# Two-layer Mamba network on one core: three chunk additions as one accumulating transfer, and a ninth GpSimd read-out in 32

## The chip, the cores and the metric
The kernel runs on one core of a Trainium2 chip. The metric is device time in microseconds (us), lower is better. A core has five engines with queues of their own: PE (TensorE), DVE (VectorE), ACT (ScalarE), POOL (GpSimd) and SP (SyncE, which here only issues DMAs), and 16 DMA engines that all of them share.

## The reference
Four layers over x of 8 sequences of 512 rows of 256: Mamba, a top-1 mixture of 8 experts, Mamba, and a butterfly network, each with a residual and a normalisation around it. The change lies in the two Mamba layers, whose heart is

```python
u = silu(conv(x) + conv_b)
delta = softplus(dt_low @ dt_proj_w.T + dt_proj_b)        # per position and channel
dA  = exp(delta[..., None] * A)                           # A: 512 channels x 16 states
dBu = delta[..., None] * B_var[:, :, None, :] * u[..., None]
h = dA * h + dBu                                          # scan over 512 positions
y = sum_n h[n] * C[n] + u * D
out = (y * silu(z)) @ out_proj_w.T
```

## The kernel before
A Mamba layer is eight batches (one sequence of 512 positions each), so there are 16 batches in two layers of eight; the text counts them g = 0 to 15. A batch's 512 channels are four chunks c = 0 to 3 of 128 partitions. The 16 states of a channel are spread over partitions and time, so that a batch is 32 equal **steps** s = 0 to 31 of 128 partitions x 1024 elements: chunk s // 8, pair of states j = s // 4 % 2, and a quarter of the chunk's channels s % 4. Chunk c is used in steps 8c to 8c + 7. All engines walk the same list of steps, each from a program written out by hand:

- **ACT** writes the decays exp(delta x A) of a step into one half of the PSUM buffer `ring` (`decays`, L838 and L840). The buffer has two halves, so the decays of step s wait for step s - 2 to be read out.
- **POOL** makes `dbu` = du_rep x B rows of a step (`input_terms`, L594) into one of `DBU` = 6 buffers, so it may be up to six steps ahead.
- **DVE** runs the scan (L1455), then the **read-out** `prod` = state x C rows (L1465). In a step with s % 4 = 1 (`by_pool`) the scan writes over `dbu` in place of `ring`, and POOL does the read-out (`read_out`, L606) five steps later in its own list. That is 8 of 32 steps.
- **PE** sums the products over states once per four steps (`state_sum`, L1182 and L1186; for steps 4n to 4n + 3 in its step 4n + 5), and between these makes everything for the next batch: transposes, input projection (L1101), convolution (L1112, at steps 8, 9, 13 and 14), the small projections (L1119, L1128), gate (L1140), output projection (L1159). `ACT_AT`, `PE_AT`, `DVE_AT` and `POOL_AT` give the steps at which each engine does its share of that work.

Softplus of the next batch is Relu and log(1 + exp(-|x|)): ACT puts the first into `delta` and the second into `du` (ln in step 23, L807, all four chunks at once). The sum of the two, and `du` = delta x u, are the work of `input_chunk`: a POOL addition (L561) and a POOL multiplication (L564) of 128 x 512, for chunk 0 of the next batch in step 28, and for chunks 1, 2 and 3 in steps 1, 8 and 15 of that batch:

```python
POOL_AT = dict(delta=(28, 1, 8, 15), norm=31, gather=5, expert=21)
```

In the first batch of a layer DVE does all of this instead (L1544 and L1548).

**SP** takes each chunk's `delta` and `du` through DRAM, to spread it over partitions: two stores of 256 KB (`store_chunk`, L375), a wait until both have landed, then eight loads of 256 KB (`spread_chunk`, L386). SP works through its list in order. Around a batch's start (`batch_inputs`) it holds: B rows for j = 0 (L368), store and spread of chunk 0, B rows for j = 1, the C rows for j = 0 after the last read-out of steps up to 27 of the batch before, the C rows for j = 1 after all its read-outs, and only behind these store and spread of chunk 1. The two waits ahead of the C rows name both engines' read-outs:

```python
last = STEPS * g - (PAIRS - j - 1) * Q - 1
sp.wait_ge(prod_made, dve_reads(last))
sp.wait_ge(pool_prod, pool_reads(last))
```

In batches 9 to 11 the tail of the expert layer is worked in as well: four gathers on POOL in step 5 (L672), four additions and statistics on DVE in step 15, a small chain of POOL instructions in step 21.

Of the kernel before, what the change touches and what calls it, by code (L numbers as in the profile page):

```python
# [5 lines left out]
ALU = mybir.AluOpType  # L6
# [10 lines left out]
def build(nc, hbm, out):  # L17
    P = 128
    B, L, D = hbm["L0_x"].shape
    DI, DCONV = hbm["L0_conv_w"].shape  # L20
    N = hbm["L0_A_log"].shape[1]
    C = DI // P
# [16 lines left out]
    Q, DL = 4, 32  # L39
# [3 lines left out]
    with ctx:  # L43
# [3 lines left out]
        def sem(name):  # L47
            return ctx.enter_context(nc.semaphore(name))
# [41 lines left out]
        STEPS = GROUPS * Q  # L90
        DBU = 6
        PRODS = 2 * Q
        POOL_READ = (1,)
        SUM_LAG = 2
        with ExitStack() as own:
            def sb1(name, shape, dt=FP32):
# [5 lines left out]
            delta = sb1("delta", [P, C, L])  # L102
            du = sb1("du", [P, C, L])
# [92 lines left out]
        dt_ps, dt_sb, sp_exp, ln_ready = sem("dt_ps"), sem("dt_sb"), sem("sp_exp"), sem("ln_ready")  # L196
        ln_first = sem("ln_first")
        delta_ready, du_ready = sem("delta_ready"), sem("du_ready")
        dd_stored = [sem(f"dd_stored{c}") for c in range(C)]
        rep_loaded = [sem("rep_loaded0"), sem("rep_loaded1")]  # L200
        stack_made = sem("stack_made")
# [87 lines left out]
            return xT[:, f - 4, :] if f < 6 else g_cols[:, f - 6, :]  # L289

        def by_pool(t):
            return t % Q in POOL_READ

        def conv_count(g, c):

# [229 lines left out]
        def _(pool):  # L525
# [30 lines left out]

            def input_chunk(g, c):

                pool.wait_ge(ln_ready, g + 1)
                pool.wait_ge(u_ready, g + 1)  # L560
                nc.gpsimd.tensor_tensor(out=delta[:, c, :], in0=delta[:, c, :], in1=du[:, c, :],  # L561
                                        op=ALU.add).then_inc(delta_ready, 1)
                pool.wait_ge(delta_ready, C * g + c + 1)
                nc.gpsimd.tensor_tensor(out=du[:, c, :], in0=delta[:, c, :], in1=half(u, g)[:, c, :],  # L564
                                        op=ALU.mult).then_inc(du_ready, 1)

# [465 lines left out]
        def _(pe):  # L1032
# [45 lines left out]
            def first_spread(g):  # L1078

                lay = g // B  # L1080
                for i in range(Q):
                    for k, t in enumerate((delta, du)):
                        if i == 0:
                            pe.wait_ge((delta_ready, du_ready)[k], C * g + 1)
                        elif i == 1:
                            pe.wait_ge(dt_sb, C * (g + 1))
                        else:
                            pe.wait_ge((delta_copied, du_copied)[k], Q * lay + i - 1)
                        for q in range(Q):
                            m = nc.tensor.matmul(spread_bank(i, k)[DL * q:DL * (q + 1), :], ident[:, DL * i:DL * (i + 1)],  # L1090
                                                 t[:, 0, :], start=True, stop=True, tile_position=(0, DL * q))
                        m.then_inc(rep_ps, 1)
                for n in (delta_copied, du_copied):
                    pe.wait_ge(n, Q * (lay + 1) - 1)
# [353 lines left out]
        def _(dve):  # L1448
# [79 lines left out]
            def mamba(lay):  # L1528
                g = lay * B
# [9 lines left out]
                for c in range(C):  # L1539
                    if c < C - 1:  # L1540
                        dve.wait_ge(ln_first, (C - 1) * lay + c + 1)
                    else:
                        dve.wait_ge(ln_ready, g + 1)
                    nc.vector.tensor_tensor(out=delta[:, c, :], in0=delta[:, c, :], in1=du[:, c, :],  # L1544
                                            op=ALU.add).then_inc(delta_ready, 1)
                    dve.wait_ge(delta_ready, C * g + c + 1)
                    dve.wait_ge(u_ready, g + 1)
                    nc.vector.tensor_tensor(out=du[:, c, :], in0=delta[:, c, :], in1=half(u, g)[:, c, :],  # L1548
                                            op=ALU.mult).then_inc(du_ready, 1)
# [268 lines left out]
```

## Time and profile before

| | |
|---|---|
| median of 3 runs | 2539.61 us (2536.28 to 2543.37) |
| the profiled execution | 2541.2 us, its span 2539.5 us |
| granted TensorE clock | 0.846 of full speed |
| busy share of the span | PE 73%, DVE 74%, ACT 53%, POOL 74% |
| Mamba, first layer | about 50 to 930 us of the span |
| expert layer | about 930 to 1400 us |
| Mamba, second layer | about 1400 to 2320 us |
| butterfly layer | from about 2330 us |

The page gives the span in 40 slices of 63.5 us. In the two Mamba stretches DVE and POOL both read 9, nine tenths or more of every slice, ACT 5 to 7 and PE 6 to 8; the DMA engines read 4 to 6. A span is the time from the first to the last instruction; in a row of a timeline the first two numbers are start and duration in us, a number after x counts merged instructions, and brackets hold the idle time just before, with what ended it.

### The profile page before, as it was taken

The page shows a single profiled execution, that of the slowest core. Times are in us where ns is not written, and L with a number is a line of the kernel's source. Part 1 is how long each engine was busy: PE and PEld are TensorE (multiplying, and loading weights), DVE is VectorE, ACT ScalarE, POOL GpSimd, SP SyncE. Part 2 cuts the span into 40 slices and gives each one's busy share as a digit, 9 for nine tenths or more (in the row PEclk, how much of TensorE's full clock was granted, in tenths as well). Part 3 has the DMA queues.
Part 4 walks back from the last instruction along what each step waited for, and adds up shares of the span by engine and source line. Part 5 has one row for each costly group of instructions (what it writes and reads, how often), then busy time and mean ns, then how long its engine had stood idle before and what let it go on. Part 6 is the DMA issues. An engine that isn't in the chain of part 4 may idle for free. (4 is left out here: it accounts for less than half of the span.)

```text
span 2539.5 us, 27948 instructions
## 1 busy us (share of the span) xinstructions
PE 1854.3 (73%) x8792; PEld 913.5 (36%) x8792; DVE 1870.9 (74%) x1456; ACT 1339.7 (53%) x2479; POOL 1875.3 (74%) x1018
## 2 busy tenths in 40 slices
PE   6756767686686551999996756676867767686998
PEld 2212222232222231888883211222222222243665
DVE  4999999999999963000034999999999999996222
ACT  5756666675766520222233565656667566673232
POOL 3999999999999936890003889999999999992000
PEclk9888978888887665999998878787788879797999
DMA  6663545536454425886543446355363545540000
GB/s 178 171 158 95 129 102 118 130 88 141 109 133 107 94 61 182 286 284 201 186 151 99 117 95 141 85 125 124 85 146 94 127 101 134 125 112 33 34 33 25
DMA packets 193233, 313.38 MB, mean 123 GB/s; under 512 B 32065, under 2 KB 83649, under 8 KB 190802
## 3 DMA queue, kind: packets, MB, share of 16 engines
q1 hardware_dynamic: 186866, 284.56, 43.8%
q0 software_dynamic: 6240, 27.27, 3.0%
q8 instruction: 62, 1.02, 0.2%
q14 instruction: 65, 0.53, 0.1%
HBM read 251.99 MB, written 56.10 MB: 121 GB/s over the span
## 5 line engine op out<-in xcount | busy, mean ns | idle before, releaser
L594 POOL TENSOR_TENSOR dbu<-du_rep,rows_bc 128x1024 f32<-128x1024 f32 x512 | 1193.6, 2358 | 97.2 <-DVE du_rep L1509 45.4
L1455 DVE TENSOR_TENSOR_SCAN ring<-ring,dbu 128x1024 f32<-128x1024 f32 x384 | 876.2, 2282 | 19.7 <-ACT ring L840 19.7
L840 ACT ACTIVATE ring<-delta_rep,a_neg 128x512 f32<-128x512 f32 (+1 forms) x1024 | 658.4, 675 | 0.8
L1465 DVE TENSOR_TENSOR prod<-ring,rows_bc 128x1024 f32<-128x1024 f32 x384 | 470.0, 1224 | 13.2
L1186 PE MATMUL y<-prod,stack 128*32 128x512 f32 x2048 | 325.9, 767 | 105.6 <-POOL prod L606 78.4
L838 ACT ACTIVATE ring<-zero_col 128x1 f32<-128x1 f32 x512 | 87.5, 171 | 571.4 <-DVE prod L1465 523.4
L606 POOL TENSOR_TENSOR prod<-dbu,rows_bc 128x1024 f32<-128x1024 f32 x128 | 301.8, 2358 | 23.5 <-DVE dbu L1455 23.3
L1455 DVE TENSOR_TENSOR_SCAN dbu<-ring,dbu 128x1024 f32<-128x1024 f32 x128 | 291.8, 2280 | 31.8 <-ACT ring L840 31.8
L1182 PE MATMUL y<-u,skip 32*32 32x512 f32 x512 | 107.5, 924 | 233.8 <-DVE prod L1465 202.8
L1662 DVE TENSOR_TENSOR yt<-pj,b 128x512 f32<-128x512 f32 x23 | 15.9, 691 | 329.4 <-PE pj L1350 329.4
L1112 PE MATMUL pj<-xs,taps 32*32 32x509 f32 (+3 forms) x1792 | 200.3, 589 | 13.4 <-ACT xs L772 13.3
L1140 PE MATMUL pj<-xT,w_in 128*128 128x512 f32 x256 | 149.8, 740 | 73.8 <-ACT x L849 55.3
L1186 PEld LDWEIGHTS y<-prod,stack 128*32 128x32 f32 x2048 | 65.5, 131 | 359.9 <-issue 320.7
L672 POOL DMA_INDIRECT yg<-y_sorted,dest x32 | 31.9, 997 | 217.4 <-DMA y_sorted<-yt 208.8
L549 POOL TENSOR_SCALAR ve<-mv 128x4 f32<-128x4 f32 x32 | 7.3, 227 | 240.1 <-DVE mv L1745 171.7
L1350 PE MATMUL pj<-w,hid 128*128 128x256 f32 x736 | 162.7, 379 | 0.0
L1350 PEld LDWEIGHTS pj<-w,hid 128*128 128x128 f32 x736 | 138.2, 190 | 17.8
L1128 PE MATMUL pj<-xd_row,w_dt 16*128 16x512 f32 (+1 forms) x112 | 86.3, 911 | 66.1 <-ACT delta L798 45.3
L962 ACT ACTIVATE hid<-ring,b 128x256 f32<-128x256 f32 x92 | 38.6, 470 | 167.9 <-PE ring L1337 167.9
L1159 PE MATMUL pj<-w_out,yz 128*128 128x256 f32 x512 | 122.4, 383 | 0.0
L1140 PEld LDWEIGHTS pj<-xT,w_in 128*128 128x128 f32 x256 | 58.1, 239 | 173.3 <-issue 139.4
L1101 PE MATMUL pj<-xT,w_in 128*128 128x512 f32 x224 | 103.9, 607 | 19.0 <-ACT xT L736 19.0
(217 smaller groups left out, 2553.4 us busy)
## 6 DMA issues: line engine op xcount, KB each, us to landing
delta_rep<-chunk_scratch SPq DMA_DIRECT2D x248, 256.0 KB, 4.7
du_rep<-chunk_scratch SPq DMA_DIRECT2D x248, 256.0 KB, 7.6
w<-in_W SPq DMA_DIRECT2D x46, 1024.0 KB, 5.7
rows_bc<-xdbl_scratch SPq DMA_DIRECT2D x256, 128.0 KB, 3.0
chunk_scratch<-delta SPq DMA_DIRECT2D x62, 256.0 KB, 2.1
chunk_scratch<-du SPq DMA_DIRECT2D x62, 256.0 KB, 2.3
bf_w<-in_up_w POOLq DMA_DIRECT2D x7, 1024.0 KB, 7.5
bf_w<-in_down_w POOLq DMA_DIRECT2D x7, 1024.0 KB, 8.0
```

Source lines behind the costliest of these rows:

```text
L594: nc.gpsimd.tensor_tensor(out=dbu[:, t % DBU, :, :], in0=du_rep[:, c % 2, i:i + 1, :].broadcast_to([P, 2, L]), in1=rows_bc[:, 0, 2 * j:2 * ...
L606: nc.gpsimd.tensor_tensor(out=prod[:, t % PRODS, :, :], in0=dbu[:, t % DBU, :, :], in1=rows_bc[:, 1, 2 * j:2 * j + 2, :], op=ALU.mult).the ...
L840: a = nc.scalar.activation(ring[:, s % 2, i, i:L], delta_rep[:, c % 2, q, i:L], ACT.Exp, scale=a_neg[:, c, q, 2 * j + i:2 * j + i + 1])
L1101: i = nc.tensor.matmul(pj[:, c % 2, :], w_in[:, k, c * P:(c + 1) * P], xT[:, k, :], start=(k == 0), stop=(k == K - 1))
L1112: i = nc.tensor.matmul(pj[rows, c % 2, k:L], taps[rows, c, PAD - k, :], xs[rows, c % 2, 0:L - k], start=(k == 0), stop=(k == PAD), tile_po ...
L1140: i = nc.tensor.matmul(pj[:, c % 2, :], w_in[:, k, DI + c * P:DI + (c + 1) * P], xT[:, k, :], start=(k == 0), stop=(k == K - 1))
L1159: m = nc.tensor.matmul(bank, half(yz, g)[:, c, i * P:(i + 1) * P], w_out[:, c, :], start=False, stop=(c == C - 1))
L1182: nc.tensor.matmul(y[rows, c % 2, :], skip[rows, c, :], half(u, g)[rows, c, :], start=True, stop=False, tile_position=(DL * q, DL * q))
L1186: m = nc.tensor.matmul(y[DL * q:DL * (q + 1), c % 2, :], stack[:, :], prod[:, (Q * n + q) % PRODS, i, :], start=False, stop=(j == PAIRS - ...
L1350: m = nc.tensor.matmul(banks[6 + s][:, r * D:(r + 1) * D], hid[:, f, r * P:(r + 1) * P], w2[:, s, f, :], start=(f == 0), stop=(f == FB - 1))
L1455: nc.vector.tensor_tensor_scan(out=term if by_pool(t) else decay, data0=decay, data1=term, initial=0.0, op0=ALU.mult, op1=ALU.add).then_in ...
L1465: nc.vector.tensor_tensor(out=prod[:, s % PRODS, :, :], in0=ring[:, s % 2, :, :], in1=rows_bc[:, 1, 2 * j:2 * j + 2, :], op=ALU.mult).then ...
```

## The change
Two things. In the 14 batches that are not first in a layer, POOL issues in step 28, before its addition for chunk 0, one DMA that adds `du` to `delta` for chunks 1 to 3 (768 KB, SBUF to SBUF); the three additions in steps 1, 8 and 15 are gone, and the multiplications there wait for the DMA's semaphore `delta_joined`. And in every batch step 27 joins the steps whose read-out is POOL's, so POOL reads out 9 of 32 and DVE 23. The counts of `delta_ready` on PE and DVE follow.

```diff
-        POOL_READ = (1,)
+        POOL_READ, POOL_READ_TOO = (1,), (27,)
...
+        delta_joined = sem("delta_joined")
...
         def by_pool(t):
-            return t % Q in POOL_READ
+            return t % Q in POOL_READ or t % STEPS in POOL_READ_TOO
...
             def input_chunk(g, c):
 
-                pool.wait_ge(ln_ready, g + 1)
-                pool.wait_ge(u_ready, g + 1)
-                nc.gpsimd.tensor_tensor(out=delta[:, c, :], in0=delta[:, c, :], in1=du[:, c, :],
-                                        op=ALU.add).then_inc(delta_ready, 1)
-                pool.wait_ge(delta_ready, C * g + c + 1)
+                if c == 0:
+                    pool.wait_ge(ln_ready, g + 1)
+                    pool.wait_ge(u_ready, g + 1)
+                    pool.dma_start(delta[:, 1:C, :], du[:, 1:C, :], accum_op=ALU.add).then_inc(delta_joined, 16)
+                    nc.gpsimd.tensor_tensor(out=delta[:, 0, :], in0=delta[:, 0, :], in1=du[:, 0, :],
+                                            op=ALU.add).then_inc(delta_ready, 1)
+                    pool.wait_ge(delta_ready, C * (g // B + 1) + g - g // B)
+                else:
+                    pool.wait_ge(delta_joined, 16 * (g - g // B))
                 nc.gpsimd.tensor_tensor(out=du[:, c, :], in0=delta[:, c, :], in1=half(u, g)[:, c, :],
                                         op=ALU.mult).then_inc(du_ready, 1)
...
-                            pe.wait_ge((delta_ready, du_ready)[k], C * g + 1)
+                            pe.wait_ge((delta_ready, du_ready)[k], ((C + B - 1) * lay, C * g)[k] + 1)
...
-                    dve.wait_ge(delta_ready, C * g + c + 1)
+                    dve.wait_ge(delta_ready, (C + B - 1) * lay + c + 1)
```

POOL's order before, from step 28 of a batch to step 2 of the next one (`ve` to `shift` are the small normalisation chain of step 31; the wait of each row in brackets):

```order
68 L561 TENSOR_TENSOR delta<-delta,du 128x512 [waits u_ready,ln_ready]
69 L564 TENSOR_TENSOR du<-delta,u 128x512 [waits delta_ready]
70 L594 TENSOR_TENSOR dbu<-du_rep,rows_bc 128x1024 [waits scan_done,rep_loaded1] x3
71 L606 TENSOR_TENSOR prod<-dbu,rows_bc 128x1024 [waits y_summed,scan_done]
72 L594 TENSOR_TENSOR dbu<-du_rep,rows_bc 128x1024 [waits pool_prod,rep_loaded1]
73 L549 TENSOR_SCALAR ve<-mv 128x4 [waits var_ready]
...
77 L594 TENSOR_TENSOR dbu<-du_rep,rows_bc 128x1024 [waits scan_done,rep_loaded0,b_rows_loaded0]
78 L561 TENSOR_TENSOR delta<-delta,du 128x512 [waits u_ready,ln_ready]
79 L564 TENSOR_TENSOR du<-delta,u 128x512 [waits delta_ready]
80 L594 TENSOR_TENSOR dbu<-du_rep,rows_bc 128x1024 [waits scan_done,rep_loaded0,b_rows_loaded0] x2
81 L606 TENSOR_TENSOR prod<-dbu,rows_bc 128x1024 [waits y_summed,scan_done]
```

The same stretch of the changed kernel:

```order
68 L563 DMA delta<-du 128x1536 [waits u_ready,ln_ready]
69 L564 TENSOR_TENSOR delta<-delta,du 128x512
70 L569 TENSOR_TENSOR du<-delta,u 128x512 [waits delta_ready]
71 L599 TENSOR_TENSOR dbu<-du_rep,rows_bc 128x1024 [waits scan_done,rep_loaded1] x3
72 L611 TENSOR_TENSOR prod<-dbu,rows_bc 128x1024 [waits y_summed,scan_done]
73 L599 TENSOR_TENSOR dbu<-du_rep,rows_bc 128x1024 [waits pool_prod,rep_loaded1]
...
78 L599 TENSOR_TENSOR dbu<-du_rep,rows_bc 128x1024 [waits scan_done,rep_loaded0,b_rows_loaded0]
79 L611 TENSOR_TENSOR prod<-dbu,rows_bc 128x1024 [waits y_summed,scan_done]
80 L569 TENSOR_TENSOR du<-delta,u 128x512 [waits delta_joined]
81 L599 TENSOR_TENSOR dbu<-du_rep,rows_bc 128x1024 [waits pool_prod,rep_loaded0,b_rows_loaded0]
82 L599 TENSOR_TENSOR dbu<-du_rep,rows_bc 128x1024 [waits scan_done,rep_loaded0,b_rows_loaded0]
83 L611 TENSOR_TENSOR prod<-dbu,rows_bc 128x1024 [waits y_summed,scan_done]
```

The issue of the DMA now stands ahead of chunk 0's addition and multiplication. Between the first `dbu` of the next batch and the read-out of step 29, which is the last of POOL's of a batch, a read-out of 128 x 1024 (step 27's) has come in and an addition of 128 x 512 has gone.

DVE before, from the statistics in step 26 through step 28 (L1455 is the scan):

```order
127 L1514 BN_STATS stats<-pj 128x6 x4
128 L1518 BN_AGGR mv<-stats 128x2 x4
129 L1455 SCALAR_TENSOR_TENSOR ring<-ring,dbu 128x1024
130 L1465 TENSOR_TENSOR prod<-ring,rows_bc 128x1024
131 L1472 TENSOR_TENSOR yz<-y,yz 128x512
132 L1455 SCALAR_TENSOR_TENSOR ring<-ring,dbu 128x1024
133 L1465 TENSOR_TENSOR prod<-ring,rows_bc 128x1024
```

and in the changed kernel:

```order
126 L1519 BN_STATS stats<-pj 128x6 x4
127 L1523 BN_AGGR mv<-stats 128x2 x4
128 L1460 SCALAR_TENSOR_TENSOR dbu<-ring,dbu 128x1024
129 L1477 TENSOR_TENSOR yz<-y,yz 128x512
130 L1460 SCALAR_TENSOR_TENSOR ring<-ring,dbu 128x1024
131 L1470 TENSOR_TENSOR prod<-ring,rows_bc 128x1024
```

The scan of step 27 writes into `dbu`, and the read-out behind it is gone from DVE.

## Rows read from the trace of the kernel before

**Rows 1.** Page, head.
```profile
span 2539.5 us, 27948 instructions
```
**Rows 2.** Timeline of DVE: the scan of step 28 in batches 0, 6, 11, 14.
```profile
145.06 2.29 DVE L1455 TENSOR_TENSOR_SCAN ring<-ring,dbu 128x1024 f32<-128x1024 f32 x1
...
799.23 2.29 DVE L1455 TENSOR_TENSOR_SCAN ring<-ring,dbu 128x1024 f32<-128x1024 f32 x1
...
1864.21 2.29 DVE L1455 TENSOR_TENSOR_SCAN ring<-ring,dbu 128x1024 f32<-128x1024 f32 x1
...
2191.50 2.29 DVE L1455 TENSOR_TENSOR_SCAN ring<-ring,dbu 128x1024 f32<-128x1024 f32 x1
```
**Rows 3.** Timeline of DVE, batch 12: scans of steps 28 to 30, read-out of 31.
```profile
1973.07 2.29 DVE L1455 TENSOR_TENSOR_SCAN ring<-ring,dbu 128x1024 f32<-128x1024 f32 x1
...
1976.53 2.28 DVE L1455 TENSOR_TENSOR_SCAN dbu<-ring,dbu 128x1024 f32<-128x1024 f32 x1
1978.73 2.27 DVE L1455 TENSOR_TENSOR_SCAN ring<-ring,dbu 128x1024 f32<-128x1024 f32 x1
...
1984.50 1.22 DVE L1465 TENSOR_TENSOR prod<-ring,rows_bc 128x1024 f32<-128x1024 f32 x1
```
**Rows 4.** Timeline of POOL, from step 28 of batch 12 through batch 13.
```profile
1955.55 1.28 POOL L561 TENSOR_TENSOR delta<-delta,du 128x512 f32<-128x512 f32 x1 [0.35 <-ACT du L807]
...
1972.59 2.35 POOL L594 TENSOR_TENSOR dbu<-du_rep,rows_bc 128x1024 f32<-128x1024 f32 x1 [0.62 <-issue]
...
1982.08 2.35 POOL L606 TENSOR_TENSOR prod<-dbu,rows_bc 128x1024 f32<-128x1024 f32 x1
...
2004.03 6.97 POOL L594 TENSOR_TENSOR dbu<-du_rep,rows_bc 128x1024 f32<-128x1024 f32 x3 [2.73 <-DMA du_rep<-chunk_scratch]
...
2022.73 2.35 POOL L606 TENSOR_TENSOR prod<-dbu,rows_bc 128x1024 f32<-128x1024 f32 x1
...
2065.18 1.28 POOL L561 TENSOR_TENSOR delta<-delta,du 128x512 f32<-128x512 f32 x1
```
**Rows 5.** Timeline of SP (DMA issues), start of batch 13: C rows, spread of chunk 1.
```profile
1985.75 1.71 SPq L368 DMA_DIRECT2D rows_bc<-xdbl_scratch  x4
...
1992.28 1.74 SPq L386 DMA_DIRECT2D delta_rep<-chunk_scratch  x4
```
**Rows 6.** Timeline of PE: the sum behind step 9's read-out, batch 13, then 14.
```profile
2025.18 1.78 PE L1182 MATMUL y<-u,skip 32*32 32x512 f32 x8 [2.37 <-issue]
...
2134.27 1.06 PE L1182 MATMUL y<-u,skip 32*32 32x512 f32 x8 [1.90 <-DVE prod L1465]
```
**Rows 7.** Timelines of ACT and DVE, batch 13: ln of step 23, and the scan of step 17.
```profile
2063.12 1.92 ACT L807 ACTIVATE du<-du 128x2048 f32<-128x2048 f32 x1
...
2043.76 2.29 DVE L1455 TENSOR_TENSOR_SCAN dbu<-ring,dbu 128x1024 f32<-128x1024 f32 x1 [3.70 <-ACT ring L840]
```
**Rows 8.** POOL's DMA issues by line: duration ns min/median/max.
```profile
L713 POOL DMA_DIRECT2D bf_w<-in_up_w x7: 573/578/607, 1003.9 to 1053.3; - x7
...
L719 POOL DMA_DIRECT2D out<-x x8: 817/829/874, 2341.2 to 2535.2; - x8
```
**Rows 9.** Windows: busy us by engine, PEclk, DMA share, GB/s.
```profile
2025.20:2026.90 1.70, 1.70 (x9) 0.14 (x10) 1.67 (x2) 1.32 (x3) 1.62 (x2) 0.55 0.05 10
2134.30:2135.30 1.00, 1.00 (x12) 0.16 (x14) 1.00 (x1) 1.00 (x3) 1.00 (x1) 1.00 0.00 0
1955.40:1961.00 5.60, 5.60 (x34) 4.13 (x36) 4.53 (x4) 4.04 (x8) 5.37 (x4) 1.00 0.57 187
1961.00:1972.60 11.60, 0.86 (x9) 0.00 (x0) 11.50 (x15) 4.18 (x9) 10.49 (x9) 0.63 0.96 210
1006.00:1012.00 6.00, 5.06 (x14) 3.92 (x15) 0.00 (x0) 2.05 (x3) 2.35 (x1) 0.53 1.02 407
```
**Rows 10.** Timelines of POOL and DVE, batch 10: `dbu` and scan of step 15.
```profile
1688.87 2.36 POOL L594 TENSOR_TENSOR dbu<-du_rep,rows_bc 128x1024 f32<-128x1024 f32 x1
...
1691.45 2.29 DVE L1455 TENSOR_TENSOR_SCAN ring<-ring,dbu 128x1024 f32<-128x1024 f32 x1
```

## The prediction
> **What bounds the kernel now.** I read the page's slices first: in both Mamba stretches DVE and POOL are busy nine tenths of the time, so neither busy share says which of them sets the pace. So I took one scan, that of step 28, through the batches [rows 2]. From batch 0 to batch 6 it moves by 654.17 us in six batches, 109.03 each; from batch 11 to 14 by 327.29 us, 109.10 each. These nine batches, 1 to 6 and 12 to 14, I call ordinary.
>
> Then I asked what DVE waits for. In an ordinary batch it never waits for a `dbu`; it waits for ACT's decays, some 3 us ahead of step 17 and 1 us ahead of step 24, where ACT has the silu of the next batch and a softplus with their table loads in between. Batch 13 shows 3.70 us ahead of step 17 [rows 7], 0.7 more than usual, and it is the batch that tells where the next bound lies. Its time can be walked around a closed loop through POOL, SP, PE and ACT:
>
> - a) POOL's addition for chunk 0 starts at 1955.55, released by ACT's ln (0.35 us idle <-ACT). The first `dbu` of batch 13 starts at 1972.59: 17.04 us. It, too, waited (0.62, "issue"), for chunk 0 to come back through DRAM, as every ordinary batch shows there [rows 4].
> - b) POOL's read-out of step 29 ends at 1982.08 + 2.35 = 1984.43, DVE's of step 31 at 1984.50 + 1.22 = 1985.72, and SP, which waits for both, issues the C rows at 1985.75: 13.16 us after the `dbu` [rows 3, 4, 5].
> - c) C rows, stores of chunk 1 and their landing, first load of the spread at 1992.28: 6.53 us [rows 5].
> - d) Chunk 1 lands and POOL makes `dbu` of step 8 at 2004.03, after 2.73 us idle for this DMA: 11.75 us [rows 4].
> - e) POOL's read-out of step 9 ends at 2022.73 + 2.35 = 2025.08: 21.05 us [rows 4].
> - f) PE starts the sum over steps 8 to 11 at 2025.18, 0.1 us later; behind it in PE's queue stand two convolutions, behind these ACT's copy of their result, and in ACT's queue behind that the decays of steps 16 and 17. Scan 17 starts at 2043.76: 18.68 us [rows 6, 7].
> - g) From there ACT and DVE walk to the ln of step 23, which ends at 2065.04, and POOL's next addition would follow 0.08 later: 21.36 us [rows 7].
>
> The sum is 109.57 us, batch 13's own period. In the others DVE's walk (108.86 in seven of the nine) is the longer by up to 1.4 us. A loop without slack beside a DVE without slack: what matters is on which of them each edit falls.
>
> **The edits.** *Step 27's read-out leaves DVE.* A step with a read-out takes DVE 1976.53 - 1973.07 = 3.46 us, one without 1978.73 - 1976.53 = 2.20 [rows 3]. That is 1.26 us per batch, and DVE alone would walk a batch in 107.6.
>
> *It goes to POOL*, for 2.35 us and a gap after it, as in [rows 4]; it stands between the first `dbu` of a batch and the read-out of step 29. Against it stands the addition that leaves the same stretch, 1.28 plus its gap. POOL's part of b, 1984.43 - 1972.59 = 11.84, becomes about 12.81. And POOL, not DVE, now ends it: DVE's 1.29 us beyond POOL go.
>
> *The additions of steps 1, 8, 15* save 1.33 us each on POOL. Step 1's is counted. Step 8's lies under the wait for chunk 1 (2.73 idle behind it) and gives nothing. Step 15's lies behind the read-out of step 9, so outside a to f; POOL gets it back in steps that it is not waited for.
>
> *The DMA's issue* stands behind the ln and ahead of chunk 0's addition, multiplication and store, at the head of a. POOL's own issues take 0.58 us where each row is one long piece and 0.83 where it is four [rows 8]; I take 0.83, for 128 rows on both sides and two of them to read, with 0.5 to 1.1 as ends.
>
> *Its transfer* runs beside B rows, store and spread of chunk 0, all in a. 768 KB at the 407 GB/s of a stretch where POOL's own queue moves [rows 9] are 1.9 us of the DMA engines; if both operands count, 3.8. From 1955.4 to 1961 they are 57% busy, so 2.4 us are free, and from there to the first `dbu` 96% [rows 9]: what does not fit delays chunk 0. Between nothing and 1.4 us by this; I take 1.0, since the store of chunk 0 waits for its slowest engine. Its landing is needed at step 1, some 20 us later, and is hidden.
>
> Here the trace shows one queue's burst filling the engines to 96%. The Trainium skill (DMA: Bandwidth & Descriptors, "Rules for kernel authors") says that issuing from another engine adds no bandwidth, as all queues run on the same 16 engines. It speaks against moving an addition onto them. Its page Collectives: The Full Stack ("The bandwidth ceiling") has an adding transfer at half the rate for its two reads; by that alone the overflow is the 1.4, and the total 5 us longer than mine.
>
> **The sum.** Around the loop: 0.83 + 1.0 + (12.81 + 0.03 - 13.16 = -0.32) = +1.5 us. In the other ordinary batches DVE's slack of up to 1.4 hides some, but there is a second cost: in batch 13 PE had idled 2.37 us before the sum, and its eight skip matmuls took 1.78 us at a granted clock of 0.55; in batch 14, after 1.90 idle, 1.06 us at 1.00 [rows 6, 9]. The first is near the lower of the clock's two levels, 1.2 of 2.4 GHz. That is 0.72 us on eight of the 24 matmuls that read-out releases; for all 24 and what follows I estimate 1.6 in f. When POOL comes later, all will idle as batch 13 did. So I put 1.5 on all nine: +13.7 us.
>
> Batches 9 to 11: `dbu` of step 15 ends 0.22 us before its scan [rows 10], and no wait in a DMA shields it. POOL there: 0.83 + 1.0 + 2.45 - 3 x 1.33 = +0.3, less the 0.22: +0.1 us each, +0.3. Last, where no loop follows (both layers' last batch and the one before it) DVE's 1.26 comes through, four times: -5.0.
>
> 13.7 + 0.3 - 5.0 = +9.0 us. The profiled execution took 2541.2 us with a span of 2539.5 [rows 1], 1.6 above the median of the runs, so 2550.2 on its basis and **2549** against the median: 0.35% slower. A measurement of this kernel can tell about 0.3%, 7.6 us, from no change.
>
> **The rivals.**
>
> *DVE's walk decides (faster).* If scan 17 can start with f shorter, or transfer and issue fit into the idle time before the first `dbu`, the nine batches run at 107.6: with all 16 batches 16 x 1.26 = -20.2, 2519. For it: POOL's busy time falls by about 0.7 us per batch, and DVE never waits for `dbu`. Against it: the loop has slack in no ordinary batch beyond 1.4 us, and every new piece is at its head. It would need a period below 108.2, so issue and overflow together under 0.7. Chance 0.17.
>
> *PE stays warm (no change).* Then f is the 1.6 us shorter. But a loop without PE remains: from `dbu` of step 8 POOL works without a pause to its next chunk 0 addition, 2065.18 - 2004.03 = 61.15 us [rows 4], less 1.33 for step 15's. In batch 13 that is 18.87 + 12.84 + 6.53 + 11.75 + 59.82 = 109.8, +0.2 over now; with about 0.3 to 0.4 for the mean, +3 + 0.3 - 5 = -2: 2538. Chance 0.28, with the cases where overflow is near nothing.
>
> *The adding transfer is slow (much slower).* If the engines add at a third or quarter of the plain rate, 3 us of overflow reach the loop, 2 more than mine in twelve batches: +24, 2573. The point from which it hurts is 2.4 us of engine time. Chance 0.12.
>
> *It doesn't do what it says:* C rows for j = 0 now wait for POOL's late read-out of step 27, some 5 us later than DVE's; they are needed by DVE's first read-out, 1985.64 + 2.3, and PE's sum over steps 24 to 27 slips as much. I find 3 us and 1 us to spare, no cost. Included above.
>
> **How the numbers follow.** My forecast 0.43, the rivals as given. The forecast's own range, with issue and transfer between 1.1 and 2.9, is 2540 to 2562; no change and part of the slow case are taken in, and below only half of the fast one is left out: 2528 to 2566. Faster by over 0.3%: 0.19; within: 0.33; slower: 0.48.
>
> **What would show it.** Right: in ordinary batches POOL ends its last read-out 2 to 3 us after DVE's of step 31; DVE's wait ahead of step 17 grows from 3 to about 6 us; PE's sum behind step 9 runs at half clock in nearly all; the step 28 scans lie 110.6 apart. Wrong: periods of 107.6 with 3 us waits (DVE decides), a chunk 0 that comes back as early as now, an issue below 0.5 us, or a wait of POOL for `delta_joined`.

## The result and the profile after

The changed kernel took 2577.3 us (median of 4 runs, 2576.5 to 2581.2) beside 2540.0 for the kernel before on the same chip: 1.47% slower, ratio 1.0147 [1.0135, 1.0160]. The forecast was 2549 with 2528 to 2566. The sign was right; the cost was 37 us, not 9. Of the traced executions below only that of the experiment e5 ran in a slower state of the chip (2657.5 us at a granted clock of 0.765, beside 2575.5 to 2587.1 in its other runs), so no total is taken from its trace.

Head of the page, the transfer's queue, and the row of its issues (KB each, median us from issue to landing):

```profile
span 2574.7 us, 27878 instructions
...
q0 software_dynamic: 8256, 38.28, 5.1%
...
delta<-du POOLq DMA_DIRECT2D x14, 768.0 KB, 7.1
```

The scan of step 28 in the same batches as [rows 2]:

```profile
142.34 2.29 DVE L1460 TENSOR_TENSOR_SCAN ring<-ring,dbu 128x1024 f32<-128x1024 f32 x1
...
811.83 2.29 DVE L1460 TENSOR_TENSOR_SCAN ring<-ring,dbu 128x1024 f32<-128x1024 f32 x1
...
1888.93 2.29 DVE L1460 TENSOR_TENSOR_SCAN ring<-ring,dbu 128x1024 f32<-128x1024 f32 x1
...
2222.84 2.29 DVE L1460 TENSOR_TENSOR_SCAN ring<-ring,dbu 128x1024 f32<-128x1024 f32 x1
```

The nine ordinary batches are now (811.83 - 142.34 + 2222.84 - 1888.93) / 9 = 111.49 us instead of 109.05: +21.9 us. From the same scans, batches 9 to 11 are longer by 10.1 us, and everything else by 3.2. The sum, 35.2, is the difference of the spans.

Batch 13 again, to be laid beside [rows 4, 5, 7]. POOL:

```profile
1984.62 0.95 POOL L563 DMA_DIRECT2D delta<-du  x1 [0.57 <-ACT du L812]
1985.33 1.56 POOL L564 TENSOR_TENSOR delta<-delta,du 128x512 f32<-128x512 f32 x1
...
2004.65 2.34 POOL L599 TENSOR_TENSOR dbu<-du_rep,rows_bc 128x1024 f32<-128x1024 f32 x1 [2.63 <-issue]
2006.96 2.34 POOL L611 TENSOR_TENSOR prod<-dbu,rows_bc 128x1024 f32<-128x1024 f32 x1
...
2015.12 2.35 POOL L611 TENSOR_TENSOR prod<-dbu,rows_bc 128x1024 f32<-128x1024 f32 x1
...
2035.51 6.98 POOL L599 TENSOR_TENSOR dbu<-du_rep,rows_bc 128x1024 f32<-128x1024 f32 x3 [2.51 <-DMA du_rep<-chunk_scratch]
...
2054.17 2.35 POOL L611 TENSOR_TENSOR prod<-dbu,rows_bc 128x1024 f32<-128x1024 f32 x1
```

SP, store and spread of chunk 0, then C rows and spread of chunk 1:

```profile
1988.26 0.34 SPq L376 DMA_DIRECT2D chunk_scratch<-delta  x1
1988.64 1.27 SPq L376 DMA_DIRECT2D chunk_scratch<-du  x1
1992.88 1.74 SPq L387 DMA_DIRECT2D delta_rep<-chunk_scratch  x4
...
2017.54 2.64 SPq L369 DMA_DIRECT2D rows_bc<-xdbl_scratch  x4
...
2023.49 1.74 SPq L387 DMA_DIRECT2D delta_rep<-chunk_scratch  x4
```

The store and the spread of chunk 0 in the kernel before:

```profile
1958.21 0.34 SPq L375 DMA_DIRECT2D chunk_scratch<-delta  x1
1958.59 0.43 SPq L375 DMA_DIRECT2D chunk_scratch<-du  x1
1960.93 1.74 SPq L386 DMA_DIRECT2D delta_rep<-chunk_scratch  x4
```

DMA issues between 1983 and 1996 us, after (first fence), and in the same place of the kernel before, 1955 to 1964 us (second):

```profile
q0 software_dynamic: 144, 0.79, 29.6%
...
delta<-du POOLq DMA_DIRECT2D x1, 768.0 KB, 6.9
...
chunk_scratch<-delta SPq DMA_DIRECT2D x1, 256.0 KB, 4.0
chunk_scratch<-du SPq DMA_DIRECT2D x1, 256.0 KB, 4.2
```

```profile
chunk_scratch<-delta SPq DMA_DIRECT2D x1, 256.0 KB, 2.1
chunk_scratch<-du SPq DMA_DIRECT2D x1, 256.0 KB, 2.3
```

DVE, the waits ahead of the scans of steps 12 and 17:

```profile
2055.32 2.30 DVE L1460 TENSOR_TENSOR_SCAN ring<-ring,dbu 128x1024 f32<-128x1024 f32 x1 [3.73 <-ACT ring L845]
...
2074.45 2.29 DVE L1460 TENSOR_TENSOR_SCAN dbu<-ring,dbu 128x1024 f32<-128x1024 f32 x1 [3.00 <-ACT ring L845]
```

The rows close the forecast's loop once more. The ln ends at 1984.32 (0.30 ahead of the issue), chunk 0's addition starts 1.00 us behind it, at 1985.33, where it was 0.08.

| piece | before | forecast | after |
|---|---|---|---|
| ln to chunk 0's addition (issue) | 0.08 | 0.91 | 1.00 |
| addition to chunk 0's store | 2.66 | 2.66 | 2.93 |
| store to first spread load | 2.72 | 3.72 | 4.62 |
| first spread load to first `dbu` | 11.66 | 11.66 | 11.77 |
| b) to the C rows | 13.16 | 12.84 | 12.89 |
| c), d), e) | 39.33 | 39.33 | 38.98 |
| f) to scan 17 | 18.68 | 18.68 | 17.93 |
| g) to the end of the next ln | 21.28 | 21.28 | 21.27 |
| sum | 109.57 | 111.08 | 111.39 |

The head of the loop, the first four rows, grew by 3.2 us against 1.8 forecast. The store says why: it lands 4.0 and 4.2 us after its issue instead of 2.1 and 2.3, after the transfer (1984.62 + 6.9 = 1991.5), and SP's issue of its second half takes 1.27 us instead of 0.43. In layer 0, where batches 1 to 6 show 4.9 to 6.5 us from store to spread (mean 5.68, before 2.88), it is more.

### The profile page after: what moved, and what is told of

The parts are those of the page before. It is cut to its first block and busy times, and to the rows that moved or that the text cites. A ratio compares the mean times of both kernels' runs of the same rounds, so it can differ in the third digit from the quotient of the medians.

```text
span 2574.7 us, 27878 instructions
## 1 busy us (share of the span) xinstructions
PE 1823.4 (71%) x8792; PEld 896.9 (35%) x8792; DVE 1857.9 (72%) x1440; ACT 1341.6 (52%) x2479; POOL 1873.4 (73%) x1006
## 5 line engine op out<-in xcount | busy, mean ns | idle before, releaser
L1460 DVE TENSOR_TENSOR_SCAN ring<-ring,dbu 128x1024 f32<-128x1024 f32 x368 | 840.3, 2283 | 51.7 <-ACT ring L845 45.9
L1470 DVE TENSOR_TENSOR prod<-ring,rows_bc 128x1024 f32<-128x1024 f32 x368 | 450.4, 1224 | 19.1 <-PE y L1191 6.6
L1460 DVE TENSOR_TENSOR_SCAN dbu<-ring,dbu 128x1024 f32<-128x1024 f32 x144 | 328.0, 2278 | 45.0 <-ACT ring L845 42.0
L611 POOL TENSOR_TENSOR prod<-dbu,rows_bc 128x1024 f32<-128x1024 f32 x144 | 339.3, 2356 | 21.9 <-DVE dbu L1460 21.7
L1187 PEld LDWEIGHTS y<-u,skip 32*32 32x32 f32 x512 | 13.2, 126 | 474.3 <-issue 303.6
L1145 PE MATMUL pj<-xT,w_in 128*128 128x512 f32 x256 | 118.9, 607 | 5.3 <-ACT yz L817 5.3
L1764 DVE TENSOR_TENSOR x<-x,pj 128x512 f32 (+1 forms) x16 | 11.0, 685 | 139.7 <-PE pj L1433 139.7
```

The costliest lines, as they stand in the source:

```text
L611: nc.gpsimd.tensor_tensor(out=prod[:, t % PRODS, :, :], in0=dbu[:, t % DBU, :, :], in1=rows_bc[:, 1, 2 * j:2 * j + 2, :], op=ALU.mult).the ...
L1145: i = nc.tensor.matmul(pj[:, c % 2, :], w_in[:, k, DI + c * P:DI + (c + 1) * P], xT[:, k, :], start=(k == 0), stop=(k == K - 1))
L1187: nc.tensor.matmul(y[rows, c % 2, :], skip[rows, c, :], half(u, g)[rows, c, :], start=True, stop=False, tile_position=(DL * q, DL * q))
L1460: nc.vector.tensor_tensor_scan(out=term if by_pool(t) else decay, data0=decay, data1=term, initial=0.0, op0=ALU.mult, op1=ALU.add).then_in ...
L1470: nc.vector.tensor_tensor(out=prod[:, s % PRODS, :, :], in0=ring[:, s % 2, :, :], in1=rows_bc[:, 1, 2 * j:2 * j + 2, :], op=ALU.mult).then ...
```

## The experiments

Every difference below is the ratio less 1 times 2540 us, since the kernel before drifted by 3 us between chips. Ordinary batches, batches 9 to 11 and the rest come from the starts of the step 28 scans, each against the profiled execution of before; that one trace can lie a few us beside its own median. For e5 the table has the ratio alone.

| version | ratio [95%] | us | ordinary (9) | 9 to 11 | rest |
|---|---|---|---|---|---|
| the change | 1.0147 [1.0135, 1.0160] | +37.3 | +21.9 | +10.1 | +3.2 |
| e1, read-out only | 1.0056 [1.0038, 1.0073] | +14.2 | +10.3 | +8.3 | +1.6 |
| e2, transfer only | 1.0030 [1.0020, 1.0039] | +7.6 | +0.3 | +4.7 | +0.8 |
| e4, 16 KB | 1.0005 [0.9993, 1.0016] | +1.3 | -3.1 | +9.0 | -2.5 |
| e14, 256 KB | 1.0023 [1.0014, 1.0033] | +5.8 | -0.5 | +7.1 | -5.4 |
| e3, plain copy | 1.0055 [1.0038, 1.0071] | +14.0 | +9.8 | +9.9 | -0.5 |
| e13, e2 with 16 KB | 0.9991 [0.9981, 1.0002] | -2.3 | -1.0 | +1.3 | +0.1 |
| e5, behind chunk 0 | 1.0146 [1.0120, 1.0172] | +37.1 | | | |
| e6, chunk 1 late | 1.0084 [1.0061, 1.0108] | +21.3 | +13.9 | +11.3 | +3.8 |
| e7, e1 and chunk 1 late | 1.0036 [1.0019, 1.0053] | +9.1 | +7.1 | +8.7 | -6.2 |
| e11, transfer at step 31 | 0.9989 [0.9980, 0.9999] | -2.8 | -4.3 | +4.6 | -5.0 |
| e8, e11 and chunk 1 late | 0.9955 [0.9936, 0.9975] | -11.4 | -10.1 | +2.8 | -1.4 |
| e10, e8, DVE reads 27 | 0.9987 [0.9977, 0.9996] | -3.3 | -1.1 | +0.6 | -0.8 |
| e12, e8 with step 19 | 0.9985 [0.9976, 0.9995] | -3.8 | -1.1 | -0.1 | -4.0 |
| e9, e8, DVE reads ahead of 9 to 11 | 0.9939 [0.9920, 0.9958] | -15.5 | -10.0 | -1.5 | -4.9 |
| e15, e9 again | 0.9945 [0.9932, 0.9959] | -14.0 | -11.1 | +1.6 | -5.4 |

Two theories stood against each other. T1: the time is lost at the head of the loop, to issue, slower addition and bytes ahead of chunk 0's store. T2: the moved read-out is the cost, since PE's sum over steps 24 to 27, and ACT's decays behind it, wait for it.

**One part alone.** e1, against the kernel before (the semaphores of before are kept):

```diff
-        POOL_READ = (1,)
+        POOL_READ, POOL_READ_TOO = (1,), (27,)
-            return t % Q in POOL_READ
+            return t % Q in POOL_READ or t % STEPS in POOL_READ_TOO
```

> Only step 27's read-out moves to POOL; the four additions stay POOL's own, no adding transfer. T1 (the transfer is the larger part: its issue, the slower addition beside it and its bytes ahead of chunk 0's store, all at the head of the loop; the read-out takes up what slack there is): about 2552, ordinary batches +1.2 us each, batches 9 to 11 +2.2 each, the last two batches of a layer -1.26 each. T2 (the moved read-out is the cost, since the sum over steps 24 to 27 and with it ACT's decays wait for it; the transfer is neutral): 2570 or more, and the waits ahead of the scans of steps 7 and 17 as long as in the changed kernel.

e2, against the change:

```diff
-        POOL_READ, POOL_READ_TOO = (1,), (27,)
+        POOL_READ, POOL_READ_TOO = (1,), ()
```

> Only the three additions move to the adding transfer; step 27 is read out by DVE as before. T1: the head of the loop is 2 to 4 us longer, POOL's additions give 1.3 us back in the stretch up to the C rows and 1.3 us later, and DVE still walks 108.86 us; about 2542 to 2555. T2: 2540 or less, the sum back by the additions that POOL no longer makes.

Measured: +14.2 and +7.6, in sum 21.8, while both together cost 37.3. T2's 2570 or more is out. T1 had e1 about right in sum, but not in the last batch of each layer: 1.26 us less was expected, and batches 7 and 15 are 0.9 and 5.0 us longer. And neither part alone is the cause. In e2 the head is as long as in the change (store to spread 4.4 to 6.3 us in the ordinary batches), and yet these batches are longer by 0.3 us in all: POOL's stretch up to step 29's read-out is 10.49 us instead of 11.85, and f goes down to 17.04 in some.

**The bytes.** e4, e14, e3 and e13, all with the transfer where the change has it:

```diff
-                    pool.dma_start(delta[:, 1:C, :], du[:, 1:C, :], accum_op=ALU.add).then_inc(delta_joined, 16)
+                    pool.dma_start(delta[:, 1, 0:32], du[:, 1, 0:32], accum_op=ALU.add).then_inc(delta_joined, 16)
```

> The changed kernel with the adding transfer cut to 32 columns of chunk 1, so the additions for chunks 1 to 3 are left out nearly whole: the issue stays, the bytes go. T1 with the bytes as the price: the store of chunk 0 to its first spread load goes back from 5.7 to about 2.8 us, ordinary batches 2 us shorter than in the changed kernel, 2550. If the issue (0.94 us) and the slower addition are the price: 2570 or more. T2: as the changed kernel, 2577, since the read-out is unchanged.

```diff
-                    pool.dma_start(delta[:, 1:C, :], du[:, 1:C, :], accum_op=ALU.add).then_inc(delta_joined, 16)
+                    pool.dma_start(delta[:, 1, :], du[:, 1, :], accum_op=ALU.add).then_inc(delta_joined, 16)
```

> The changed kernel with the adding transfer for chunk 1 alone, 256 KB instead of 768 (the additions for chunks 2 and 3 are left out). If the cost is engine time that grows with the bytes: store of chunk 0 to first spread load about 3.5 us, and 2545 plus a third of 33, 2556. If there is a point up to which the engines have room (2.4 us in my forecast) and only what lies beyond it counts: 2545 to 2548.

```diff
-                    pool.dma_start(delta[:, 1:C, :], du[:, 1:C, :], accum_op=ALU.add).then_inc(delta_joined, 16)
+                    pool.dma_start(delta[:, 1:C, :], du[:, 1:C, :]).then_inc(delta_joined, 16)
```

> The changed kernel with the adding transfer as a plain copy of the same 768 KB (the addition of chunks 1 to 3 is left out). The kernel with 32 columns showed that the bytes are worth about 33 us. If any 768 KB ahead of chunk 0's store costs that (T1a): 2577 as the changed kernel, store of chunk 0 to first spread load 5.7 us in layer 0. If it is the adding that is slow (T1b): that stretch falls to 4 us or less, 2560 or below.

e13 has both the 32 columns of e4 and the `POOL_READ_TOO = ()` of e2:

> The kernel with the adding transfer alone (step 27 read out by DVE, 2549), its transfer cut to 32 columns of chunk 1, so the additions for chunks 1 to 3 are left out nearly whole. With the read-out on POOL the bytes cost 33 us (2577 against 2545). If bytes and read-out share one slack, which each alone uses up and both together overrun: here the bytes cost 5 to 10 us, 2540 to 2544. If the bytes have a price of their own: 33 us here too, 2516.

These four leave out all or part of the additions for chunks 1 to 3, so only their times are of use. The transfer's queue and its way from issue to landing, in e3, e14 and e4 in turn:

```profile
q0 software_dynamic: 8256, 38.28, 4.2%
...
delta<-du POOLq DMA_DIRECT2D x14, 768.0 KB, 5.4
```

```profile
q0 software_dynamic: 8256, 30.94, 3.9%
...
delta<-du POOLq DMA_DIRECT2D x14, 256.0 KB, 4.5
```

```profile
q0 software_dynamic: 8256, 27.50, 3.2%
...
delta<-du POOLq DMA_DIRECT2D x14, 16.0 KB, 3.7
```

POOL's groups, the addition of chunk 0 and the issue ahead of it (busy us, mean ns), in e4, then in e3:

```profile
L564 POOL TENSOR_TENSOR delta<-delta,du 128x512 f32<-128x512 f32 x14 | 22.0, 1572 | 0.0
L563 POOL DMA_DIRECT2D delta<-du x14 | 13.4, 958 | 3.9 <-ACT du L812 3.7 <-issue 0.2
```

```profile
L564 POOL TENSOR_TENSOR delta<-delta,du 128x512 f32<-128x512 f32 x14 | 18.0, 1283 | 0.4
L563 POOL DMA_DIRECT2D delta<-du x14 | 9.0, 642 | 4.3 <-ACT du L812 4.2
```

The kernel before had 27.27 MB and 3.0% in this queue. Share times span, less that of before, over 14 transfers, gives the time of 16 engines that one takes (to about 0.2 us, as the shares are rounded):

| transfer | engine time | to landing | store to spread, ordinary | us |
|---|---|---|---|---|
| none (before) | | | 2.83 | 0 |
| adding, 16 KB | 0.4 | 3.7 | 2.72 | +1.3 |
| adding, 256 KB | 1.6 | 4.5 | 3.13 | +5.8 |
| plain, 768 KB | 2.2 | 5.4 | 4.31 | +14.0 |
| adding, 768 KB | 3.9 | 7.1 | 5.31 | +37.3 |

So the bytes are worth 36 of the 37 us, with an interval of about 3 us on e4 (by the medians, from which the later expectations start, e4 is 3.8 us above before and the bytes are worth 33). They don't count in proportion: the first third costs 4.5, the rest 31.5. e14's expectation had 2556 by proportion or 2545 to 2548 by a point from which they count; 2547.1 is the second. The adding itself costs 23 us against a plain copy of the same bytes; e3's chunk 0 addition is also back at 1.28 us and its issue at 0.64. e13 against e2 shows that the price depends on what stands beside it: the same bytes cost 10 us where DVE reads out step 27, and 36 where POOL does. They share one slack. The bytes are not the cost everywhere: by the traces e4 is 25 us below the change in the ordinary batches, but in batches 9 to 11 by 1.1 only. Nor is it the granted TensorE clock, which is 0.833 in the change and 0.833 in e4 (0.846 before).

**The place.** e11, against the change (at the end of POOL's step, in `mamba`):

```diff
-                    pool.dma_start(delta[:, 1:C, :], du[:, 1:C, :], accum_op=ALU.add).then_inc(delta_joined, 16)
...
+                        if s == STEPS - 1 and b < B - 1:
+                            pool.dma_start(delta[:, 1:C, :], du[:, 1:C, :], accum_op=ALU.add).then_inc(delta_joined, 16)
```

> The changed kernel with one thing else: the adding transfer is issued at the end of step 31, not in step 28. Same transfer, same read-outs, chunk 1's multiplication at step 1. If the place of the transfer is the cause (issue, slower addition and bytes ahead of chunk 0's store, all in the loop): store of chunk 0 to first spread load back at 2.7 us, ordinary batches at or just above DVE's own 107.6, 2531 to 2540. If a transfer costs what it costs wherever it stands, or the read-out is the cause: 2560 or more.

POOL's addition and issue in e11, and SP's store and spread of chunk 0 ahead of its batch 3:

```profile
L563 POOL TENSOR_TENSOR delta<-delta,du 128x512 f32<-128x512 f32 x14 | 17.8, 1274 | 2.6 <-ACT du L813 2.6
L633 POOL DMA_DIRECT2D delta<-du x14 | 13.5, 964 | 0.0
```

```profile
349.18 0.34 SPq L376 DMA_DIRECT2D chunk_scratch<-delta  x1
349.57 0.47 SPq L376 DMA_DIRECT2D chunk_scratch<-du  x1
352.31 1.74 SPq L387 DMA_DIRECT2D delta_rep<-chunk_scratch  x4
```

With the same transfer three steps later the change costs nothing: -2.8 us instead of +37.3. Store to spread is 3.13 us here (in the change, in the same batch, 5.99), and 2.82 in the mean of the nine (before, 2.83). Issue and slower addition have left the head as well, but e4 keeps both there and costs 1.3. So this is the run that names the cause. It has a small price of its own: POOL now waits for the transfer ahead of chunk 1's multiplication, some 0.7 us, and b is 13.0 to 13.7 us instead of 12.8.

e5 moved it only behind chunk 0's multiplication, in the same step:

> The changed kernel with the transfer issued behind chunk 0's addition and multiplication instead of ahead of them, still in step 28. If issue and slower addition count (1.3 us at the head, 12 batches): 2562. If what counts is that the bytes are in the engines when chunk 0's store and its landing pass: no more than 5 us off 2577, as the transfer now starts together with the store.

It came out at +37.1, as the second expectation had it. Issue and slower addition are gone from the head there, so the place relative to store and spread decides. Its trace shows that the store need not be the one that suffers. In batch 13 transfer and store are issued within 0.1 us of each other, and the first spread load follows the store after 2.80 us, as before; but the loads land late, and the first `dbu` comes 15.82 us behind the first of them instead of 11.66:

```profile
2058.36 0.34 SPq L376 DMA_DIRECT2D chunk_scratch<-delta  x1
...
2061.16 3.63 SPq L387 DMA_DIRECT2D delta_rep<-chunk_scratch  x4
...
2076.98 2.34 POOL L600 TENSOR_TENSOR dbu<-du_rep,rows_bc 128x1024 f32<-128x1024 f32 x1 [3.91 <-issue]
```

The median landing of those loads, in e5 (2057 to 2072 us) and in the kernel before (1957 to 1972 us):

```profile
delta_rep<-chunk_scratch SPq DMA_DIRECT2D x4, 256.0 KB, 7.4
```

```profile
delta_rep<-chunk_scratch SPq DMA_DIRECT2D x4, 256.0 KB, 4.4
```

Seven of the nine ordinary batches look like this one; in 2 and 5 the store's landing is late instead. From chunk 0's addition to the first `dbu` it is 21.1 us in the mean, 17.4 before: nearly all of the transfer's 3.9 us falls on chunk 0's way.

**Chunk 1's multiplication.** e6 is the change, e7 is e1, e8 is e11, each with one number changed:

```diff
-        POOL_AT = dict(delta=(28, 1, 8, 15), norm=31, gather=5, expert=21)
+        POOL_AT = dict(delta=(28, 3, 8, 15), norm=31, gather=5, expert=21)
```

> The changed kernel with chunk 1's multiplication at step 3 instead of 1, behind the read-outs of steps 27 and 29. POOL's stretch from the first dbu to the read-out of step 29 falls from 12.81 to about 11.8. If the loop of POOL, SP, PE and ACT sets the time: 1 us less in twelve batches, 2565. If the DMA alone sets it (chunk 0 late) and the stretch has slack: 2577.

> No adding transfer; step 27's read-out on POOL, addition and multiplication of chunk 1 at step 3. Beside the kernel with the transfer at step 31 (2532) it tells what the transfer itself is worth once it is out of the way. If little: POOL's stretch up to the read-out of step 29 is 11.6, DVE's 107.6 decides in the ordinary batches, 2530 to 2536. If POOL needs the 1.3 us of each addition back: 2540 or more, with dbu late in batches 9 to 11.

> The same adding transfer, but issued by POOL at the end of step 31, after chunk 0's store and spread are under way, and chunk 1's multiplication at step 3 instead of 1; step 27's read-out on POOL. T1: the issue lies in POOL's idle time ahead of the batch's first dbu and its bytes behind chunk 0's, so the loop is about as long as before and the walk of DVE (107.6) decides in some batches: 2520 to 2540. T2: the read-out is still late: 2565 or more.

e6: 16 us less than the change, POOL's stretch of b at 11.80. A loop that sets the time was to give 12, a stretch with slack nothing; it is the loop, and it gave more than I had reckoned. e8 is clearly below the kernel before, at -11.4: its ordinary batches, from batch 2 on, take 107.58 us in seven of eight, DVE's own walk. The scan of step 28 in its batches 1 and 6:

```profile
253.28 2.29 DVE L1461 TENSOR_TENSOR_SCAN ring<-ring,dbu 128x1024 f32<-128x1024 f32 x1
...
791.20 2.29 DVE L1461 TENSOR_TENSOR_SCAN ring<-ring,dbu 128x1024 f32<-128x1024 f32 x1
```

e7 missed: 2530 to 2536 was expected, +9.1 measured. There the addition too stands at step 3, and from the C rows to `dbu` of step 8 it takes 19.1 us in all nine ordinary batches, in e8 16.5 to 17.7. So once out of the way the transfer and the additions that it replaces are worth 20 us (e8 against e7), and these rows put part of it down to chunk 1, which can go later without being late.

**Which read-out, and where.** e10 is e8 with `POOL_READ_TOO = ()`, e12 is e8 with `POOL_READ_TOO = (19,)`, and e9 is e8 with

```diff
-            return t % Q in POOL_READ or t % STEPS in POOL_READ_TOO
+            return t % Q in POOL_READ or t % STEPS in POOL_READ_TOO and t // STEPS not in (8, 9, 10)
```

(and DVE's loop asks `by_pool(STEPS * g + s)`).

> Transfer at step 31, chunk 1's multiplication at step 3, but step 27 read out by DVE as before. With the loop out of the way DVE's walk of 108.86 decides in all nine ordinary batches: 2536 to 2541, no change against before, so the 8 us of the version with the read-out on POOL are DVE's 1.26 us. If the freed additions are what makes that version faster: 2532 here too.

> As the version with the transfer at step 31 (2532), but the read-out that moves is step 19's, not 27's: POOL makes it behind the read-out of step 17, outside the stretch from the first dbu to the C rows, and PE's sum over steps 24 to 27 waits for DVE alone. If what is left over (batches 1, 9 to 11, 15) comes from POOL being late at the batch's start: 2524 to 2529. If POOL's walk from dbu 8 to its next chunk 0 addition is now the longest: 2536 to 2545.

> As the version with the transfer at step 31 (2532), but in the batches ahead of 9, 10 and 11 DVE keeps step 27's read-out. Those three took 118.55, 117.58 and 117.02 against 117.63, 116.40 and 116.34 before, with DVE waiting for a dbu at step 7. If the read-out on POOL makes them so: 2.4 us less in sum or more, 2527 to 2530. If it is something else of the change in them (the transfer): 2532.

> The fastest version so far again, in more rounds: transfer at step 31, chunk 1's multiplication at step 3, step 27's read-out on POOL except in batches 8 to 10. 2522 to 2528, ratio 0.992 to 0.996 with a narrower interval.

e10 gave -3.3 with 108.87 in eight of nine ordinary batches: DVE's walk with the read-out back in it, 1.29 us more. So the 8 us between e10 and e8 are the read-out's, and they exist only where the loop isn't in the way. e12's result, -3.8, or 2536.2, lies in the second range offered, 2536 to 2545, but not for the reason that stood with it, POOL's walk. The DVE rows of its batch 3, steps 22 and 24:

```profile
446.95 2.30 DVE L1461 TENSOR_TENSOR_SCAN ring<-ring,dbu 128x1024 f32<-128x1024 f32 x1 [0.20 <-ACT ring L846]
...
455.94 2.30 DVE L1461 TENSOR_TENSOR_SCAN ring<-ring,dbu 128x1024 f32<-128x1024 f32 x1 [1.97 <-ACT ring L846]
```

Between steps 17 and 24 ACT sets the pace; the wait ahead of step 24 was 1.0 and is now 1.97, and 0.20 came new. What DVE saves at step 19 it waits for behind. A read-out is worth its 1.26 us only outside that stretch.

e9 took 4.1 us off e8 by the ratios (2524.9 us, 2527 to 2530 was expected), and in the traces batches 9 to 11 are 4.3 shorter. Repeated in more rounds (e15, 2522 to 2528 expected) it is at 2528.4 us beside 2541.0: 0.9945 [0.9932, 0.9959], faster than both kernels. But there batches 9 to 11 are only 1.2 us shorter than in e8, and its interval overlaps e8's: that the version beats the kernel before is shown, that it beats e8 is likely and no more.

## Why the forecast was right in sign and wrong in size

On the trace's own basis, the ordinary batches were to get longer by 13.7 us and did by 21.9; batches 9 to 11 by 0.3, and did by 10.1; the rest was to get shorter by 5.0, and got longer by 3.2. So the three parts of the sum missed by 8.2, 9.8 and 8.2 us. The steps that failed are the overflow of the transfer, put at 1.0 us a batch and measured at 2.5; the margin of batches 9 to 11; and the "no cost" for a later read-out, with the -1.26 us of the last batches that rested on it. A fourth, the clock term, erred the other way.

- **The bound.** The closed loop through POOL, SP, PE and ACT was the right frame. (Two details were misread: six of the nine batches took 108.85 to 108.87, not seven. And the "under 0.7" of the first rival doesn't follow from the loop, which even without issue and overflow stays at 109.25 in batch 13.) It closes with the rows of after, and e11 and e8 show it from the other side: take the head back, and DVE's walk is the longer.
- **The issue** was put at 0.83 (0.5 to 1.1): it delays the addition by 0.92. Not in the sum was that the addition beside it takes 1.56 instead of 1.28.
- **The transfer's overflow failed by its size.** I had it at 1.0, at most 1.4; it is 1.9 in batch 13, 2.8 in layer 0 and 2.5 in the mean of the nine. The engine time was bounded well: 3.8 "if both operands count", 3.9 measured (0.296 x 13 us in the window, and from the queue's share). The mistake was the room. I counted 2.4 us free over all of 1955.4 to 1961 [rows 9], but chunk 0's store is issued 2.7 us after the addition starts; what is free behind that came too late for it. So not 2.4 us found room but 1.4 (3.9 less 2.5), and in e14 1.3 (1.6 less 0.3). The rule of the Trainium skill (Collectives: The Full Stack, "The bandwidth ceiling") that an adding transfer runs at half the rate is near what is measured here, 3.9 against 2.2 us; by it alone the total would still have been 5 us above mine. The Trainium skill's rule that another queue adds no bandwidth (DMA: Bandwidth & Descriptors, "Rules for kernel authors") agrees too: the two queues' rows of that window, 29.6% for q0 beside the store's doubled landing.
- **POOL's part of b** came as forecast: 12.81 was forecast from the first `dbu` to the end of the read-out of step 29 (2015.12 + 2.35 - 2004.65 = 12.82 in batch 13), and POOL ends it, by 4.2 us and more, where 2 to 3 were forecast.
- **The clock term was wrong.** PE was to idle and run the sum behind step 9 at half clock in nearly all. It does in batch 1 (1.83 us at a granted clock of 0.55), and doesn't in batch 3 (1.06 us at 1.00). PE's rows of batch 1, then batch 3:

```profile
200.61 1.83 PE L1187 MATMUL y<-u,skip 32*32 32x512 f32 x8 [2.61 <-DVE prod L1470]
```

```profile
423.76 1.06 PE L1187 MATMUL y<-u,skip 32*32 32x512 f32 x8 [0.82 <-issue]
```

  Of the ordinary batches only 1 and 12 look like the first, with f = 18.69. In six of the others f is 17.04 to 17.07, since PE's own work ahead of it comes later too and leaves it 0.8 to 0.9 us idle. Nor is the idle time alone enough: in e1's batches 12 and 13 PE idles 2.6 us ahead of this sum and still takes 1.06 us for it. The rival "PE stays warm" had this part right and gave 1.2 us per batch back, in the mean of the nine; that hid how far the head was off.
- **Batches 9 to 11** failed: I read the margin at step 15 (0.22), behind which one addition stood, and not at steps 6 to 8, ahead of which the new read-out stands together with the longer head. Batch 11, step 7:

```profile
1805.74 2.30 DVE L1460 TENSOR_TENSOR_SCAN ring<-ring,dbu 128x1024 f32<-128x1024 f32 x1 [1.26 <-POOL dbu L599]
```

  All three batches have this wait, and one of 1.4 to 1.7 us for ACT ahead of step 9. It is mostly the moved read-out that is dear there, not the bytes: e1 is at +8.3 and e4 at +9.0. With the same head and the read-out on DVE (e2) the wait at step 7 is 0.24 us at most and the three cost 4.7; e9, with neither, has neither wait.
- **"3 us and 1 us to spare, no cost"** failed for PE's sum. In batch 3 the sum over the next steps stands behind it, ACT's copy waits for PE, and the scan of step 7 for ACT:

```profile
403.42 0.60 ACT L861 ACTIVATE yg<-y 128x512 f32<-128x512 f32 x1 [3.79 <-PE y L1232]
```

```profile
405.33 2.30 DVE L1460 TENSOR_TENSOR_SCAN ring<-ring,dbu 128x1024 f32<-128x1024 f32 x1 [2.54 <-ACT ring L845]
```

  In the ordinary batches of before DVE waited at steps 17 and 24 only. Most of this wait comes off the one at step 17, which stayed at 3.0 to 4.9 instead of 6; in the last batch of each layer nothing takes it up, so batches 7 and 15, which were to be 1.26 us shorter each, are 1.3 and 4.2 longer. T2's chain exists, but it costs only in company. The company need not be the longer head: e1 has none, yet waits 2.1 us at step 7 in batches 7 and 15, with chunk 1's addition still in POOL's stretch. e8 has the same read-out without either, no wait at step 7 in its ordinary batches, and its batch 7 is 1.3 us shorter than before. (The term says "both layers' last batch and the one before it", but 6 and 14 are among the nine already; the four that are left are 0, 7, 8 and 15.)

The adding-transfer rival (2573, 0.12) was the nearest, in part by luck: its total was right, its reason half so, and batches 9 to 11 and the last ones were not in it. The engines add at 0.56 of the plain rate, not a third or a quarter; what made it dear is the place.

Open: why the store waits longer behind the same transfer in layer 0 than in layer 1 (5.68 against 4.57 us to the spread; with the plain copy 4.30 and 4.34), and why batch 15 is longer by 4.2 us. Either edit alone makes it so (e1 5.0, e2 3.8), and in e8 1.0 is left.

## What to carry to other kernels

Where a transfer is moved off a compute engine, look for the next small transfer that the critical loop sends through the same DMA engines, and count as room only what is free before that one is issued. Issued together with it, the same transfer cost as much (e5), since the loads behind the store then met it; here three steps decided between +37 and -3 us. Two edits that each use up the same slack must be costed together: 14 and 8 us alone were 37 as a pair. And work taken off an engine pays only in stretches that this engine sets itself: in the ordinary batches step 27's read-out paid 1.3 us once the loop was out of the way (e8 against e10), step 19's nothing (e12).

## What the runs showed that was not expected

- A GpSimd addition of 128 x 512 directly behind the issue of an adding transfer takes 1.57 us instead of 1.27, even with 16 KB to move; behind a plain one it takes 1.28. The issue itself takes 0.96 us, the plain one's 0.64.
- In the change the transfer counts 0.79 MB in the queue's bytes, once, and close to twice the plain copy's engine time.
- SP's own issue of a store lengthened from 0.43 to 1.27 us while the transfer was in the engines.
